# Edge scores of a graph attention kernel: eight fused multiply-and-sum operations per step

**Trace summary.** One profiled execution on the slowest core, in us unless ns is written; L12 is line 12 of the kernel. 1 busy time (PEld: TensorE's weight loads), 2 busy tenths in 40 slices (PEclk: granted clock), 3 DMA queues, 4 the chain that ended last, 5 costly groups with the idle time before them and its releaser, 6 DMA issues. The chain is left out here.

```text
span 2777.9 us, 51627 instructions
## 1 busy us (share of the span) xinstructions
PE 2184.2 (79%) x9168; PEld 1501.1 (54%) x9169; DVE 2077.5 (75%) x6464; ACT 1313.8 (47%) x4776; POOL 1427.4 (51%) x1563
## 2 busy tenths in 40 slices
PE   7999946777787877777877878748999998288980
PEld 3555534555555545555555545447777777266760
DVE  4666544999999999999999999827777776344446
ACT  1222220666776776666777767813443433022220
POOL 2222203766666666666666666115666666244440
PEclk9999987999999999999999999978999999699995
DMA  3333204776666666666666666251121221233338
GB/s 106 103 104 102 87 23 132 232 214 205 198 199 195 192 194 197 196 198 200 190 194 195 197 195 200 61 161 61 57 71 59 62 68 53 60 94 92 98 88 285
DMA packets 196217, 389.83 MB, mean 140 GB/s; under 512 B 41501, under 2 KB 113453, under 8 KB 196065
## 3 DMA queue, kind: packets, MB, share of 16 engines
q0 software_dynamic: 97024, 259.51, 33.1%
q1 hardware_dynamic: 91026, 121.99, 13.8%
q10 hardware_dynamic: 8015, 6.92, 0.8%
HBM read 326.99 MB, written 61.11 MB: 140 GB/s over the span
## 5 line engine op out<-in xcount | busy, mean ns | idle before, releaser
L864 POOL DMA_INDIRECT e_kv<-kv_rows,e_idx x880 | 862.6, 980 | 498.1 <-ACT e_wv L1046 232.2
L1046 ACT ACTIVATE e_wv<-e_kv,e_ex 128x65 f32<-128x65 f32 x3520 | 871.4, 338 | 130.8 <-PE e_pa L1109 127.8
L1099 PE MATMUL e_pq<-slots,e_ohT 125*128 x1760 | 503.0, 410 | 69.3 <-DVE e_ohT L896 59.1
L1109 PE MATMUL e_pa<-e_wv,e_oh 128*125 128x260 f32 x1760 | 502.9, 409 | 13.6 <-ACT e_wv L1046 4.8
L1099 PEld LDWEIGHTS e_pq<-slots,e_ohT 125*128 125x128 f32 x1760 | 320.4, 197 | 219.3 <-issue 183.9
L908 DVE TENSOR_TENSOR e_prod<-e_pq,e_kv 128x512 f32<-128x512 f32 x440 | 297.7, 677 | 73.7 <-issue 54.5
L1109 PEld LDWEIGHTS e_pa<-e_wv,e_oh 128*125 128x125 f32 x1760 | 301.5, 191 | 77.5 <-ACT e_wv L1046 17.0
L914 DVE TENSOR_REDUCE e_score<-e_prod 128x8 f32<-128x512 f32 x440 | 297.3, 676 | 2.6 <-issue 0.8
L1808 POOL DMA_INDIRECT expert_rows<-m_y,m_dest x108 | 127.7, 1182 | 192.0 <-DVE m_y L1890 185.2
L929 DVE SCALAR_TENSOR_TENSOR slots<-slots,e_keep,e_pa 125x260 f32 x440 | 208.9, 475 | 14.0 <-PE e_pa L1109 7.8
L1662 PE MATMUL d_pffn<-d_W,d_fT 128*125 128x256 f32 x800 | 203.5, 406 | 0.0
(11 more groups left out here) (288 smaller groups left out, 3391.2 us busy)
## 6 DMA issues: line engine op xcount, KB each, us to landing
e_rb<-step_rows SPq DMA_DIRECT2D x55, 512.0 KB, 5.4
e_kv<-kv_rows,e_idx POOLq DMA_INDIRECT x880, 3.8
m_tk<-token_rows SPq DMA_DIRECT2D x108, 126.0 KB
kv_rows<-n_kv SPq DMA_DIRECT2D x50, 252.0 KB
f_ya<-expert_rows SPq DMA_DIRECT2D x25, 448.0 KB
n_xt<-in_x_dram SPq DMA_DIRECT2D x25, 250.0 KB
skip_rows<-n_s SPq DMA_DIRECT2D x50, 125.0 KB
mixq_rows<-n_qm SPq DMA_DIRECT2D x50, 125.0 KB
```

What stands on the lines that cost most here:

```text
L864: pool.indirect_dma_start(out=kv[:, k.ring, s, j, :], out_offset=None, in_=kv_d[:, :], in_offset=bass.IndirectOffsetOnAxis(ap=idx[:, k.rin ...
L1046: m = act.activation(w4[:, j, h, :], kv[:, k.ring, s, j, D + h * VH:D + (h + 1) * VH], ACT.Copy, scale=ex[:, k.ring, h, 2 * s + j:2 * s + ...
L1099: m = pe.matmul(pq[s % 2][0:EP, j * D:(j + 1) * D], ohT[:, s % OR, j, :], c.slots[:, ds(n + 1, 1), 0:D].rearrange("p a d -> p (a d)"), sta ...
L1109: m = pe.matmul(pa[s % 2][0:P, 0:SLOT], oh[:, s % OR, j, :], wv[:, k.place(s), j, :], start=j == 0, stop=j == 1)
```

**Starting point.**

| | before |
|---|---|
| median time (three runs, 2770.55 to 2779.27) | 2776.08 us |
| the profiled execution's own time | 2779.77 us |
| its span | 2777.9 us |
| busy over the span: PE, DVE, ACT, POOL | 2184.2, 2077.5, 1313.8, 1427.4 us |
| busy from 450 to 1700 us: PE, DVE, ACT, POOL | 982.67, 1147.82, 850.60, 824.24 us |
| DMA share in that stretch | 0.69 |
| idle time of DVE before the product (L908), 600 to 1500 us | 49.0 us |

**Task.**

```python
qi = q[dst]                      # (E, 4, 64)
kj = k[src]
vj = v[src]
alpha = jnp.sum(qi * kj, axis=-1) / jnp.sqrt(jnp.float32(D))
m = jax.ops.segment_max(alpha, dst, num_segments=n)
ex = jnp.exp(alpha - m[dst])
```

**Modification.** The product and the sum become, for each of the two edge halves and the four heads, one operation that multiplies 64 columns of the queries (in PSUM) with 64 columns of the keys and writes the sum of the products to one column of score. The semaphore between product and sum goes; TensorE now waits for the scores of a step before it refills that step's query buffer.

```diff
                 wait(dve, S["scored"], q)
-                dve.tensor_tensor(prod[:, :, :], pq[s % 2][0:EP, :].rearrange("p (j d) -> p j d", j=2),
-                                  kv[:, k.ring, s, :, 0:D], ALU.mult).then_inc(S["prod"], 1)
-
-            def score_sum(k, s):
-                q = k.c * SPC + s
-                dve.wait_ge(S["prod"], q + 1)
-                dve.tensor_reduce(score[:, k.ring, :, 2 * s:2 * s + 2].rearrange("p h j -> p j h"),
-                                  prod[:, :, :].rearrange("p j (h d) -> p j h d", h=H), AX, ALU.add
-                                  ).then_inc(S["scored"], 1)
+                for j in range(2):
+                    for h in range(H):
+                        at = slice(h * HD, (h + 1) * HD)
+                        m = dve.scalar_tensor_tensor(prod[:, j, at], pq[s % 2][0:EP, j * D + h * HD:j * D + (h + 1) * HD], 1.0,
+                                                     kv[:, k.ring, s, j, at], ALU.mult, ALU.mult,
+                                                     accum_out=score[:, k.ring, h, 2 * s + j:2 * s + j + 1])
+                m.then_inc(S["scored"], 1)
...
-                    if nxt.step(s - 1):
-                        score_sum(*nxt.step(s - 1))
...
-                wait(pe, S["prod"], q - 1)
+                wait(pe, S["scored"], q - 1)
```

More of the change, by code:

```diff
@@ L827, in edge_phase @@
         s_gath = [[sem(f"rows_in{r}_{s}") for s in range(SPC // 2)] for r in range(RING)]
-        names = ("idx_staged", "gather_go", "onehot", "onehotT", "query_rows", "prod", "scored",
+        names = ("idx_staged", "gather_go", "onehot", "onehotT", "query_rows", "scored",
                  "masked", "marks", "scoreT", "marksT", "fwd_own", "ends", "fwd_rows", "fwd_carry", "bwd_own",
```

**Forecast.** VectorE was taken to bound the edge stage: 2.08 us added against 1.19 us removed gives 0.89 us per step, 392 us in 440 steps, less about 50 us, some 340 us; forecast 3120 us, range 2940 to 3320 us.

**After the run.** The edit cost 0.87% of the run time.

| | before | after |
|---|---|---|
| median time, four runs each | 2777.68 us | 2801.22 us |
| ratio to before, 95% interval | | 1.0087, 1.0064 to 1.0110 |
| span of the profiled execution | 2777.9 us | 2798.9 us |
| edge stage, first to last VectorE instruction | 1359.6 us | 1380.8 us |
| VectorE instructions | 6464 | 12624 |

The kernel became slower by 0.87%, about 24 us, where 340 us were forecast. The 21 us between the two spans are the 21 us by which the edge stage grew.

What follows compares the result with a forecast made beforehand.

Steps and rivals of the forecast that it cites:

- the forecast's own sum: Edge stage, per step: eight times 0.26 us added, 1.19 us removed, so 0.89 us more; 392 us in 440 steps.
- the sign: Whole kernel: slower by over 0.3%, chance 0.91; faster by over 0.3% had 0.06.
- What bounds the stage: Edge stage: VectorE sets the pace, busy 1147.82 of 1250 us, so a step costs the distance between instruction starts.
- The price of one fused operation: VectorE scores in the edge stage: each 64-column operation with its written sum costs 0.26 us, eight cost 2.08 us.
- The product was put at 0.19 us: VectorE scores: one 64-column operation without its sum, at 1.07 ns per column and about 0.12 us fixed.
- The sum was put at 0.07 us: VectorE scores: writing out one operation's sum, taken below the 0.10 us seen on ScalarE.
- The 50 us that were to come back: Idle time before the product, 49.0 us from 600 to 1500, waits for gathered rows; slower VectorE regains about 50 us.

**Why the prediction was wrong.**

The kernel became slower, as forecast, but by 24 us and not by 340, and for another reason. With the measured price of the fused operations the forecast's own sum gives a gain: 0.03 us less per step, 13 us in 440 steps. That the sign came out right was luck.

What bounds the stage. The forecast had VectorE setting the pace of the edge stage, so that distances between starts are what counts. This held: the whole growth of the span, 21 us, lies in that stage, and the sum of these distances gives it.

The price of one fused operation, 0.26 us, is the step that failed. Measured were 0.145 us, so eight cost 1.16 us instead of 2.08 and lie a little below the product and sum that they replace. Both terms were too large:

- The product was put at 0.19 us, with a fixed part of 0.12 us taken from an addition of 260 columns that starts 0.40 us before the next operation. That addition reads its factor from a column of SBUF, while the fused operation has a constant. With the factor from a column of ones in the changed kernel the distance rose from 0.145 to 0.204 us and the time to 2951.07 us, so 0.059 us of the 0.12 are an estimate of the column's part. Without the sums the distance was 0.131 us; less 64 columns at 1.07 ns, this leaves 0.063 us fixed, near the 0.05 us of the product with two operands. The Trainium skill, "Vector Engine (DVE) Microarchitecture Reference", section "Measured stream behaviour on trn2", gives 1.0417 ns per column and about 75 ns per instruction; that makes an estimate of 142 ns for 64 columns. The trace agrees within a tenth: 145 ns with the sum, 131 ns without.
- The sum was put at 0.07 us, from a read of ScalarE's accumulator. VectorE has such an instruction too, 0.08 us long in its row, but it starts together with the next operation. With the sums left out the distance fell only from 0.145 to 0.131 us: 0.014 us.

The 50 us that were to come back hardly did. The forecast took the idle time before the product (49.0 us from 600 to 1500 us) for waiting for gathered rows. After the change 39.7 us of idle time stand in front of the scores in that window. Nearly all of it is the turn of the loop: 12 waits of 3.0 to 3.6 us, one every 74 us, at the same place of the loop body, here behind 985.54 us:

```profile
985.54 0.15 DVE L989 SCALAR_TENSOR_TENSOR e_fix<-e_marks,e_fix 1x4 f32<-1x4 f32 x1
988.74 0.23 DVE L911 SCALAR_TENSOR_TENSOR e_prod<-e_pq,e_kv 128x64 f32<-128x64 f32 x1 [3.05 <-issue]
```

The queue's rows on the loop's own line in this stretch show the branch at 985.6 us and nothing more until 988.4 us:

```profile
L588 DVEq COMPARE_BRANCH  x1: 63/63/63, 985.6 to 985.6; - x1
L588 DVEq FUSED_REGOPS  x1: 74/74/74, 988.4 to 988.4; - x1
```

The waits stayed when VectorE was made 150 us slower by the column factor (34.3 us in 11 waits), which a wait for gathered rows would not. The Trainium skill, "Runtime: NRT & Kernel Launch", section "Instruction fetch mechanics", says that a taken branch to a target outside the fetched window stalls for a fetch. The trace has a stall at each branch, 3.1 us long on average; that it is a fetch no run here shows, as none removed the branch.

What the forecast did not see is the main cause of the measured outcome. The fused operations are 17 us cheaper on the engine than what they replaced, but they leave the issue of VectorE's instructions uncovered, which costs 45 us (with 7 us gained elsewhere, 21 in sum). A register load with its register instructions, 0.6 us in the queue, stands in each step between the one-hot operation e_ohT and the one behind it, e_oh. In the changed kernel e_oh starts 0.74 us after the load's start at the earliest. When the load begins, the engine has 0.42 us of work left in front of e_ohT (median) and e_ohT itself, 0.26 us: 0.68 us, too little. Before the change the load began no earlier (0.39 us in the median), but the sum of 0.6 us stood between e_ohT and e_oh, so that 1.25 us lay in front of e_oh. From the start of e_ohT to the end of the addition a step now takes 1.124 us instead of 1.021. With the operations made longer by the column factor, and nothing else changed, the load began 0.83 us ahead, the stretch fell to 0.997 us and the waits behind the scores disappeared. The kernel before became slower too, 2794.26 us, when its load was moved behind e_oh, where only about 0.8 us of work is left for it.

TensorE is not the cause, though the trace names it for some of these waits: e_oh waits for a sum that the addition before it had already waited past, and with the load moved behind e_oh in the changed kernel (2790.92 us) the wait left this operation and appeared at the addition. The load is not all of it either: without it the changed kernel still took 2785.44 us against 2770.44 us for the kernel before without it. In the changed kernel with its load, pauses of 0.3 to 0.35 us in VectorE's queue come on top at four fixed places in each turn of the loop; without the load, the addition waits for its issue about 1 us once in each turn. What makes these pauses was not tried and stays open.

How far ahead the queue runs fits a count of instructions: the Trainium skill, "TensorE: Matmul & The Clock Gate", section "Architectural detail: the array is 16× 32×32, not 1× 128×128", gives VectorE a queue of 8. Eight entries are four operations with their reads, an estimate of 0.58 us at 0.145 us each and 0.82 us at 0.204. The trace agrees in these two: in nine steps of ten the load starts at most 0.54 us ahead of e_ohT in the first case, and the median is 0.83 us in the second. With the sums left out, eight operations of 0.131 us would be an estimate of 1.05 us, but the median was 0.62 us, so there something else held the queue back. No run changed the length of the queue.

**What to carry to other kernels.**

Replacing two long operations by many short ones is not priced by the engine's time alone: the engine runs out of work while its queue is held by a register load, register instructions or a pause, here with 0.68 us of work in hand where 0.74 us were needed. Before such a change, look at the queue's own rows between the operations and ask which long operation hides them now, the one in front or the one behind. And take the fixed cost of an operation from a row with the same kinds of operands: a factor from a column is not a constant.

**What the runs showed of the hardware.**

- The read of VectorE's accumulator is 0.08 us long in its row, but adds only 0.014 us from start to start.
- A per-partition factor from SBUF instead of a constant adds 0.059 us to a three-operand VectorE operation of 64 columns (0.204 against 0.145 us).
- A turn of the loop costs VectorE 3.0 to 4.3 us of idle time in these kernels, without a row in its queue between the branch and the next register instruction.
- A register load of VectorE takes 0.30 us, and with its register instructions about 0.6 us of the queue.
- VectorE ran at most 0.55 us ahead of the load's place with operations of 0.145 us, and 0.85 us with operations of 0.204 us.
